# Causal attention: transposed scores stored by pairs of tiles, value products with a two-tile moving operand, and another order of TensorE's work

## The edit

The transposed tiles of steps (0, 2), (1, 3), (4, 6) and (5, 7) share a buffer, in which both tiles' columns of one key tile are reached by one access. One product with v now has 256 moving columns (two query tiles) for the key tiles that both have, and one of 128 for the one that only the longer has. The products of a unit are no longer made tile by tile in every step, but by pairs in even steps: the first four key tiles of pair 0 in step 6, and in the next unit the rest of it in step 0, pairs 1 and 2 in step 2, pair 3 in step 4. Short tiles are turned, both heads, at the head of their (odd) step, ahead of the scores. The output products stand in step 4 and step 7; VectorE's gathers and additions move to later steps, behind the copies of the scores.

```diff
+    PAIR_STEPS = ((0, 2), (1, 3), (4, 6), (5, 7))
+
-    T_LAG, V_LAG = 2, 3
+    PAIR_STEPS = ((0, 2), (1, 3), (4, 6), (5, 7))
+
+    T_LAG = 2
     PROJECT = {1: (0, 1), 3: (2, 3), 5: (4, 5)}
     HALF = S // 2
     flat = "p a n -> p (a n)"
 
     def tile_of(n):
         return TILES[n]
+
+    def place(n):
+
+        return 4 * (1 - n % 2) + n // 2
+
+    def turned_tile(n, h):
+
+        return eT[n // 4 * 2 + n % 2][h][:, n // 2 % 2]
...
-        eT = [[sb(f"eT{r}{h}", [P, S]) for h in range(2)] for r in range(RING)]
+        eT = [[sb(f"eT{pair}{h}", [P, 2, max(TILES[m] for m in PAIR_STEPS[pair]) + 1, P]) for h in range(2)] for pair in range(4)]
...
-                def values(u, k, n, first):
-
-                    i = tile_of(n)
-                    if n in (0, 1) and not first:
-                        pe.wait_ge(x_ready, 2 * u - (n == 0))
-                    for bank in range(2):
-                        pe.wait_ge(eT_out[bank], chunks(u, n, 1 if wide(n) else bank, bank) + 1)
-                    for t in range(i + 1):
+                def values(u, k, pair, part=(0, TPB), first=False):
+
+                    one, two = PAIR_STEPS[pair]
+                    shared = min(tile_of(one), tile_of(two)) + 1
+                    if pair < 2 and part[0] == 0 and not first:
+                        pe.wait_ge(x_ready, 2 * u - 1 + pair)
+                    if part[0] == 0:
+                        for bank in range(2):
+                            pe.wait_ge(eT_out[bank], chunks(u, two, 1 if wide(two) else bank, bank) + 1)
+                    for t in range(part[0], min(part[1], shared)):
                         for h in range(2):
-                            m = pe.matmul(o[64 * h:64 * h + 64, i // 4, (i % 4) * P:(i % 4 + 1) * P],
-                                          v[k][:, t, 64 * h:64 * h + 64], eT[n % RING][h][:, t * P:(t + 1) * P],
-                                          start=(t == 0), stop=(t == i), skip_group_check=True)
-                    if i in (4, 3):
+                            m = pe.matmul(o[64 * h:64 * h + 64, place(one) // 4, place(one) % 4 * P:(place(one) % 4 + 2) * P],
+                                          v[k][:, t, 64 * h:64 * h + 64], eT[pair][h][:, :, t, :],
+                                          start=(t == 0), stop=False, skip_group_check=True)
+                    if part[1] == TPB:
+                        longer = max(one, two, key=tile_of)
+                        for h in range(2):
+                            m = pe.matmul(o[64 * h:64 * h + 64, place(longer) // 4, place(longer) % 4 * P:(place(longer) % 4 + 1) * P],
+                                          v[k][:, shared, 64 * h:64 * h + 64], turned_tile(longer, h)[:, shared, :],
+                                          start=False, stop=True, skip_group_check=True)
+                    if pair >= 2:
                         m.then_inc(o_ready, 1)
 
                 def output(u, k, half):
@@ -1537,19 +1554,30 @@
                     pe.wait_ge(oT_ready, 2 * u + half + 1)
                     bank = 1 - half
                     for t in range(4):
-                        m = pe.matmul(o[:, bank, t * P:(t + 1) * P], oT[:, (4 * bank + t) * P:(4 * bank + t + 1) * P],
+                        at = (7 - t if bank else t) * P
+                        m = pe.matmul(o[:, bank, t * P:(t + 1) * P], oT[:, at:at + P],
                                       wo[k][:], start=True, stop=True)
                     m.then_inc(y_ready, 1)
 
-                def trailing(u, k, n, first):
-
-                    if n - V_LAG >= 0 or not first:
-                        uv, kv, nv = earlier(u, k, n - V_LAG)
-                        values(uv, kv, nv, first and n - V_LAG >= 0)
-                        if nv == TICKS - 1:
-                            output(uv, kv, 0)
-                        if nv == 0 and not (first and n - V_LAG >= 0):
-                            output(uv - 1, 1 - kv, 1)
+                def behind(u, k, n, first, last):
+
+                    if n % 2 and not last:
+                        for m in PROJECT.get(n, ()):
+                            project(u + 1, m)
+                    if n == 6:
+                        values(u, k, 0, (0, 4), first)
+                    if first:
+                        return
+                    if n == 7:
+                        output(u - 1, 1 - k, 1)
+                    if n == 0:
+                        values(u - 1, 1 - k, 0, (4, TPB))
+                    if n == 2:
+                        values(u - 1, 1 - k, 1, first=(isinstance(u, int) and u == 1))
+                        values(u - 1, 1 - k, 2)
+                    if n == 4:
+                        values(u - 1, 1 - k, 3)
+                        output(u - 1, 1 - k, 0)
 
                 def unit(u, k, first=False, last=False):
                     for n in range(TICKS):
@@ -1557,24 +1585,26 @@
                         ut, kt, nt = earlier(u, k, n - T_LAG)
                         if turns:
                             transpose(ut, nt, 0, first and n - T_LAG >= 0)
+                        if turns and n % 2:
+                            transpose(ut, nt, 1, first and n - T_LAG >= 0)
                         scores(u, k, n, first, last)
-                        if not last:
-                            for m in PROJECT.get(n, ()):
-                                project(u + 1, m)
-                        if turns:
+                        if turns and n % 2 == 0:
                             transpose(ut, nt, 1, first and n - T_LAG >= 0)
-                        trailing(u, k, n, first)
+                        behind(u, k, n, first, last)
 
                 pe.wait_ge(corner_ready, 1)
                 for m in range(6):
                     project(0, m, first=True)
                 over_units(pe, unit)
                 u, k = UNITS - 1, (UNITS - 1) % 2
-                for n in range(TICKS, TICKS + V_LAG):
-                    if n - T_LAG < TICKS:
-                        transpose(u, n - T_LAG, 0, False)
-                        transpose(u, n - T_LAG, 1, False)
-                    values(u, k, n - V_LAG, False)
+                for h in range(2):
+                    transpose(u, 6, h, False)
+                values(u, k, 0, (4, TPB))
+                for h in range(2):
+                    transpose(u, 7, h, False)
+                values(u, k, 1)
+                values(u, k, 2)
+                values(u, k, 3)
...
-                            dve.tensor_copy(eT[n % RING][h][:, at * P:(at + tiles) * P], turn[:, 0, 0:tiles * P])\
+                            dve.tensor_copy(turned_tile(n, h)[:, at:at + tiles, :].rearrange("p t q -> p (t q)"), turn[:, 0, 0:tiles * P])\
...
-                        if n == 3 and not first:
-                            add(u - 1, 0)
-                        if n in (2, 3) and not first:
-                            gather(u - 1, n - 2)
-                        if n == 4 and not first:
-                            add(u - 1, 1)
                         if turns:
                             evacuate(ut, nt, 0)
                         if n > 0 or not first:
@@ -1628,6 +1652,13 @@
                         if turns:
                             evacuate(ut, nt, 1)
                         copy_out(u, n, 1)
+                        if n == 3 and not first:
+                            gather(u - 1, 0)
+                        if n == 5 and not first:
+                            gather(u - 1, 1)
+                            add(u - 1, 0)
+                        if n == 0 and not (isinstance(u, int) and u < 2):
+                            add(u - 2, 1)
...
                         ut, kt, nt = earlier(u, k, n - T_LAG)
                         if turns:
                             evacuate(ut, nt, 0)
+                        if turns and n % 2:
+                            evacuate(ut, nt, 1)
                         exp(u, n, 0)
                         if not last and n in PROJECT:
                             project_out(u + 1, PROJECT[n][0], 1 - k)
-                        if turns:
+                        if turns and n % 2 == 0:
                             evacuate(ut, nt, 1)
                         exp(u, n, 1)
                         if not last and n in PROJECT:
```

More of the change, by code:

```diff
@@ L1638, in _ @@
                     evacuate(u, n, 1)
+                add(u - 1, 1)
                 gather(u, 0)
@@ L1661, in evacuate @@
                             act.wait_ge(turned[1], chunks(u, n, h, 1) + 1)
-                            act.activation(eT[n % RING][h][:, at * P:(at + tiles) * P], turn[:, 1, 0:tiles * P],
+                            act.activation(turned_tile(n, h)[:, at:at + tiles, :].rearrange("p t q -> p (t q)"), turn[:, 1, 0:tiles * P],
                                            ACT.Copy).then_inc(eT_out[1], 1)
```

## The program it belongs to

```python
qkv = jnp.einsum('bnd,ed->bne', xn, w_qkv)
q, k, v = jnp.split(qkv, 3, axis=-1)
...
sim = jnp.einsum('bhid,bhjd->bhij', q, k)
...
sim = jnp.where(causal, mask_value, sim)
sim = sim - jax.lax.stop_gradient(jnp.max(sim, axis=-1, keepdims=True))
attn = jax.nn.softmax(sim, axis=-1)
out = jnp.einsum('bhij,bhjd->bhid', attn, v)
out = out.transpose(0, 2, 1, 3).reshape(b, n, INNER)
return jnp.einsum('bne,de->bnd', out, w_out) + b_out
```

## Where the time went without the edit

| what | value |
|---|---|
| time, three runs | 3722.98 us median (3722.61 to 3732.91) |
| the profiled execution's own time | 3723.46 us |
| its span | 3721.7 us |
| mean granted TensorE clock | 0.966 of full speed |
| value products (line 1528) first and last | 1633.5 and 2871.1 us |
| stretch 1680 to 2840 us, 30 units (60 score copies of tile 7): PE busy | 1099.43 of 1160 us, granted clock 1.00 |
| the same stretch: DVE, ACT and POOL busy | 633.87, 618.12 and 375.98 us |
| the same stretch: GpSimd's scaling waited for VectorE's reciprocal; ScalarE's exponential for VectorE's copies | 786.6 us; 399.5 us |

### One profiled run, no edit

The page is one execution under the profiler, slowest core; times in us unless marked ns, Lnnn a source line. Parts: engine busy times, 40 slices in busy tenths (PEclk is TensorE's granted clock), DMA queues, the critical chain, the costliest instruction groups (busy, mean ns, idle before and its releaser), DMA issues. The chain is left out here.

```text
span 3721.7 us, 77077 instructions
## 1 busy us (share of the span) xinstructions
PE 3207.6 (86%) x28486; PEld 2018.8 (54%) x28612; DVE 2102.9 (57%) x4204; ACT 2087.8 (56%) x3388; POOL 1727.1 (46%) x1348
## 2 busy tenths in 40 slices
PE   6599999858889888579999999999998588899885
PEld 4222222635566666346666666666665355666663
DVE  4200000468887777455555555555556688777773
ACT  2499999335555555345555555555554355555552
POOL 1100000168888888223333333333332688888882
PEclk9799999979999999889999999999999799999998
DMA  1122221021111111000000000000000211111111
GB/s 34 22 37 39 36 38 25 7 83 38 34 35 35 35 34 30 14 9 10 6 6 8 6 6 8 6 8 6 6 8 2 85 35 34 35 35 35 34 31 32
DMA packets 124408, 95.75 MB, mean 26 GB/s; under 512 B 80448, under 2 KB 100544, under 8 KB 123968
## 3 DMA queue, kind: packets, MB, share of 16 engines
q1 hardware_dynamic: 122784, 89.41, 11.0%
q10 hardware_dynamic: 1440, 3.80, 0.3%
HBM read 22.90 MB, written 2.10 MB: 7 GB/s over the span
## 5 line engine op out<-in xcount | busy, mean ns | idle before, releaser
L1703 POOL TENSOR_SCALAR e<-e,inv 128x768 f32<-128x768 f32 (+7 forms) x512 | 375.0, 745 | 845.2 <-DVE inv L1599 845.2
L1668 ACT ACTIVATE e<-e,nmax 128x768 f32<-128x768 f32 (+7 forms) x512 | 396.0, 774 | 434.4 <-DVE e L1594 431.2
L530 ACT ACTIVATE e<-slot 128x1024 f32<-128x1024 f32 x512 | 472.6, 1091 | 38.5 <-PE slot L466 38.5
L1594 DVE TENSOR_SCALAR_CACHE_REDUCE e<-slot 128x768 f32<-128x768 f32 (+7 forms) x512 | 375.7, 753 | 161.4 <-PE slot L1504 161.4
L1515 PE MATMUL slot<-ident,e 128*128 128x128 f32 x2304 | 354.7, 281 | 32.5 <-DVE eT L1587 28.2
L880 POOL TENSOR_TENSOR inv_norm<-floored,minus_half 128x16 f32<-128x16 f32 x128 | 374.1, 2923 | 10.7
L1498 PE MATMUL slot<-key,q 64*128 64x512 f32 (+3 forms) x1536 | 317.2, 517 | 38.2 <-DVE e L1594 37.0
L1117 ACT ACTIVATE probT<-slot 128x1024 f32<-128x1024 f32 x128 | 131.0, 1023 | 372.1 <-PE slot L973 372.1
L852 POOL TENSOR_TENSOR prob<-prob,inv_total 128x1024 f32<-128x1024 f32 x128 | 242.7, 1896 | 200.8 <-DVE inv_total L1209 200.8
L873 POOL TENSOR_TENSOR rot<-cosine,sine 128x1024 f32<-128x1024 f32 x128 | 302.0, 2360 | 53.0 <-DVE sine L1191 52.8
L1587 DVE COPY eT<-slot 128x512 f32<-128x512 f32 (+3 forms) x384 | 237.8, 619 | 149.7 <-PE slot L1515 149.7
(11 more groups left out here) (156 smaller groups left out, 6322.1 us busy)
## 6 DMA issues: line engine op xcount, KB each, us to landing
v_mix<-v SPq DMA_DIRECT2D x256, 128.0 KB, 2.3
w_qkv<-in_causal_w_dram SPq DMA_DIRECT2D x32, 192.0 KB
query<-q_hi SPq DMA_DIRECT2D x128, 32.0 KB
keys<-q_hi SPq DMA_DIRECT2D x128, 32.0 KB
query<-q_lo SPq DMA_DIRECT2D x128, 32.0 KB
keys<-q_lo SPq DMA_DIRECT2D x128, 32.0 KB
hs<-H SPq DMA_DIRECT2D x32, 128.0 KB
h1s<-H SPq DMA_DIRECT2D x32, 128.0 KB
```

The source lines that it names most:

```text
L530: act.activation(e[n % E_RING][:], c.slots[n % RING][:].rearrange(flat), ACT.Exp, scale=2 * SCALE).then_inc(e_ready, 1)
L1594: dve.tensor_scalar(e[n % RING][h][:, 0:cols], c.slots[h][:].rearrange(flat)[:, 0:cols], -1.0, None, ALU.mult, ALU.min, accum_out=nmax[:, ...
L1668: act.activation(part, part, ACT.Exp, bias=nmax[:, n, h:h + 1], scale=-1.0, accum_out=total[:, n, h:h + 1]).then_inc(e_ready, 1)
L1703: pool.tensor_scalar(part, part, inv[:, n, h:h + 1], 1.0, ALU.mult, ALU.mult).then_inc(scaled, 1)
```

## Timing with the edit

The edit saved 2.1% of the run time.

The changed kernel takes 3647.27 us (median of 4 runs, 3644.16 to 3654.03) against 3722.8 us (4 runs) for the kernel before: a recorded ratio of 0.9787, 95% interval 0.9776 to 0.9799 (the two medians by themselves divide to 0.9797), or 75.5 us less. The forecast was 3678 us. Nearly all of it lies in the causal attention: with spans of 3721.7 and 3642.4 us, TensorE's last group of this stage ends at 2873.51 us before (start 2871.49 plus 2.02) and at 2796.17 us after (2794.12 plus 2.05), 77.3 of the 79.3 us between the spans.

The account below looks back on a forecast made before the run. TensorE was taken to bound the attention; 1.0 us from fewer groups plus 0.7 us of waits gave at most 1.7 us a unit, near 1.4 after contention, 45 us over 32 units: 3678 us, between 3645 and 3710 us.

Parts of the forecast that it names:

- the 38.7 us of the prediction: Causal attention before the change: TensorE's time for one unit, counted over 30 units, with 1.9 us of it waits.
- The wide value product saves nothing: Value products in attention: two-tile products stream as many columns, so the 144 instructions' 7.9 us a unit should stay.
- Fewer changes of work: TensorE in attention: some 45 groups a unit become about 37, at 0.13 us each, saving 1.0 us.
- Waits: TensorE's waits for score and transpose copies in attention: most go, new ones come, 1.2 us a unit in place of 1.9.
- The new waits: Odd steps cover ScalarE's projection copies too little: about 0.4 us in three steps, less in one; step 2 perhaps 0.2 us.
- The wait for GpSimd's scaling of tile 7: Step 2 of a unit: the scaled tile 7 comes perhaps 0.2 us late for TensorE.
- The old waits: TensorE before the change: 1.9 us a unit; from 1680 to 2840 us, 32.6 us for score copies, 24.1 us for transpose copies.
- contention: Allowance in the attention's sum for something lost: from 1.7 us a unit at most to near 1.4.

## Looking back

### Why the prediction was wrong

The direction and the bottleneck were right: TensorE bounds the attention, the change takes waits and changes of work from it, and the rest of the kernel moves by only 2.0 of the 79.3 us between the two spans. The size was not: 45 us were forecast and 75.5 us measured, at the fast end of the range of 3645 to 3710 us. The likeliest gain was put at 1.4 us in each of the 32 units, a unit being a pair of heads of one batch in eight steps; the traces show 2.76 us (39.26 to 36.50; the 38.7 us of the prediction counted 30 units in a stretch that holds 29.5). No term stood for the end of the stage: in all 32 units 2.76 us would be 88 us, but from the last unit's first score copy on the changed kernel takes 46.2 us and the kernel before 39.9, so that 77.3 us are left.

**The wide value product saves nothing.** This held. With every 256-column product taken apart into two of 128 columns in the same places, the kernel took 3648.43 us against 3647.27, and the value products 8.46 us a unit against 8.39. The Trainium skill, in Perfetto Trace Analysis, section Matmuls, says that larger matmuls are more efficient where possible; for these products the measurement decides, and shows no gain. The Trainium skill, in TensorE: Matmul & The Clock Gate, section Step-by-step: what each phase is for, says that the weights of the next tile load while the present one is multiplied; the nearly equal times with 80 and with 144 value instructions agree.

**Fewer changes of work: 1.0 us forecast.** This held roughly. A line through the value groups before (1.89 us for 32 instructions, 1.03 for 16) gives 0.0538 us an instruction and 0.17 us a group. Four places fewer are 0.7 us; the transposes went from 10.22 to 9.77 us with four groups fewer. Together that is 1.1 us. It is arithmetic on two traces: no run took the changes of work away alone. The run that only turned both short heads at once, in the kernel before, gained nothing (3728.33 us against 3726.93 beside it): its transposes took 10.09 us in place of 10.22, since waits of TensorE parted three of the four joined groups again, and its projections 5.81 us in place of 5.53. So the price of a change of work is not one figure.

**Waits: 1.9 to 1.2 us forecast. This is the step that failed.** The prediction let 0.7 us of TensorE's waits go, 1.9 us less 1.2 us of new ones. The recorded idle time fell from 1.89 to 0.40 us in one unit, 1.5 us. Three sizes were off:

- The new waits were counted too high. TensorE was to wait about 0.4 us for ScalarE's projection copies in each of the three steps that project (1, 3 and 5), less in one. Only step 5's wait came, and it is 0.40 us. That agreement is in part luck: the prediction's two times for step 5, 2234.1 us for the last copy and 2233.0 us for when it is asked for, are 1.1 us apart. Only without the short tile's copy between the two exponentials, which held the second one back from about 2232.23 to 2232.92 us before, do 0.4 us remain, and the prediction did not say so. In steps 1 and 3 ScalarE's last projection copy is in time or nearly so: in step 1 it ends at 2209.30 us and the next scores, free of TensorE's other work only at 2209.64, do not wait; in step 3 it ends at 2219.51 and the scores start at 2219.63, 1.04 us after the seven transposes ahead of them, which take 0.91 us where nothing waits. I had read one step and carried it to three. The wait for GpSimd's scaling of tile 7, put at 0.2 us, seems to be there and hidden: GpSimd ends the first head of tile 7 at about 2208.5 us (two scalings, 2.21 us from 2207.37), the transposes start at 2208.62, and the projections ahead of them take 2.00 us in place of the 1.82 of step 3.
- The old waits were counted too low. The value groups before take 9.41 us in a unit, where the line gives 144 x 0.0538 + 8 x 0.17 = 9.1 us. The excess is in the three groups of 4, 8 and 12 instructions (0.44, 0.79 and 0.88 us against 0.39, 0.60 and 0.82), which stand ahead of transposes that wait, or ahead of a gap. So some 0.3 us of waiting probably lies under the modelled ends of the products; this is an estimate.
- 0.3 us were taken off for contention, for which no row spoke.

The measured sum closes: 1.5 us of recorded idle time, 0.3 us of hidden waits and 1.1 us of changes of work, less 0.18 us that the projections grew, are 2.7 of the 2.76 us.

**The main cause of the gain** is that TensorE waits less for the engines that empty PSUM: 0.40 us in a unit in place of 1.89, 1.5 of the 2.76 us on record, and some 1.8 with the estimated hidden part. It needs two parts of the change together. With the value products moved and the short tiles turned in the old order the kernel took 3709.27 us (ratio 0.9946); with both short heads ahead of the scores and the value products in their old places it took 3728.33 us (1.0003); with both, 3647.27 us (0.9787). The first part puts enough work behind wide scores: with 2.5 us of value products moved from there to the step after, the kernel took 3680.97 us, and TensorE waited 0.81 us a unit ahead of the next scores, for ScalarE's copy of the transposes out of PSUM bank 1. The second part is an order on two engines, and the two have to fit. With TensorE's order as changed, and only the short tile's copy put back between ScalarE's two exponentials, the kernel took 3693.03 us, 45.8 us more. With the copy put back likewise and the second short head turned between scores and projections it took 3674.02 us, 26.8 us more, and with the head turned behind the projections 3709.27 us, 62.0 us more. Ahead of the exponentials the copy, of 0.3 to 0.6 us, runs while ScalarE idles anyway. Between them, with TensorE's order as changed, it holds back the last projection copy (waits of 1.15 us a unit in place of 0.40) and the emptying of PSUM bank 1 (0.48 us). The Trainium skill, in TensorE: Matmul & The Clock Gate, section Architectural detail, says that ScalarE's queue is strictly first in, first out; the trace with the short turn behind the projections agrees, where ScalarE idles 0.37 us for a transpose while the exponential behind it waits.

The prediction spoke of ScalarE only as two exponentials and two copies to be covered. That the change also alters ScalarE's own queue, in a few lines of the diff, had no term in it, though its 0.4 us rests on that, and without those lines the gain is 33 us (3693.03 against the 3725.57 us of the kernel before, measured beside it). What stays open is how the part of 2.76 us that is not recorded idle time divides between changes of work and hidden waits, and how much of the second part's effect each step has.

No run put back the two other moves of the change, VectorE's gathers and additions and TensorE's output products. VectorE's are an unlikely cause: in the unit before they start at 2212.69, 2218.85, 2219.46 and 2224.63 us, in steps 2 to 4, while TensorE waits at the heads of steps 1, 5 and 7, behind score and transpose copies alone. The output products are two groups of 1 us a unit, now in steps 4 and 7; what their place is worth is not shown.

### What to carry to other kernels

When TensorE is 95% busy, follow for each of its waits the queue of the engine that ends it, and place copies out of PSUM where that engine idles; a copy of 0.3 to 0.6 us moved within ScalarE's queue cost 45.8 us here, and the choice of product width about 1 us. Move both queues together: the same place of the copy cost between 26.8 and 62.0 us, by where TensorE made the transposes. Put the long work behind the step whose results take longest to copy out, and check in the same sum what then covers the short steps. Price each step of a loop from its own rows: a wait read in one step does not hold for its neighbours.

### What the runs showed of the hardware

Joining value products to twice the moving columns left the time nearly unchanged: in one unit 64 instructions of 256 columns took 7.21 us and 128 of 128 columns 7.28 us, 0.113 and 0.057 us each. The recorded idle time of TensorE can be less than its waiting, by an estimate: in the kernel before, the eight groups of value products took 9.41 us a unit, 0.3 us more than the groups that nothing holds up give, and four instructions ahead of a wait took 0.44 us in place of 0.39. And two waits of TensorE for different engines can stand at one place: in the kernel before, TensorE waited 30.8 us from 1680 to 2760 us for VectorE's score copies; with both short heads turned ahead of the scores it waited 25.1 us for ScalarE's copies there instead, and a unit took 39.28 us in place of 39.26.
